# Layer 1 keys and values from one column-tiled product, with the keys brought to their rows through DRAM

**Profiler page.** How to read it: one execution, slowest core, us unless ns; L and a number is a source line. 1 busy time by engine, 2 the same in 40 slices (tenths; PEclk the granted TensorE clock), 3 DMA queues, 4 the chain that set the end, 5 groups by cost and what they waited for, 6 DMA issues and landing times.

```text
span 1903.7 us, 55010 instructions
## 1 busy us (share of the span) xinstructions
PE 1840.5 (97%) x18660; PEld 1696.0 (89%) x18660; DVE 1518.9 (80%) x6787; ACT 1538.4 (81%) x5586; POOL 1294.2 (68%) x1328
## 2 busy tenths in 40 slices
PE   5999999999999999999999999999999999999974
PEld 4899999999999999999999999999999999999963
DVE  6768888888888888888888888888888888878764
ACT  4688888888888888888888888888888888888864
POOL 3547776767776767777766777766777776777654
PEclk9999999999999999999999999999999999999997
DMA  6434444444444444454434454444444444444332
GB/s 208 131 84 116 111 119 111 115 110 115 107 118 120 115 107 114 104 123 121 116 99 121 101 125 118 114 102 118 111 118 118 110 107 113 112 116 114 88 83 56
DMA packets 215273, 214.49 MB, mean 113 GB/s; under 512 B 29904, under 2 KB 197456, under 8 KB 214992
## 3 DMA queue, kind: packets, MB, share of 16 engines
q1 hardware_dynamic: 214992, 210.97, 44.5%
HBM read 67.23 MB, written 9.44 MB: 40 GB/s over the span
## 4 chain that ended last, share of the span: by engine, by line
PE 94%; DMA 2%; DVE 1%; ACT 1%; POOL 1%; issue 1%; SPq 0%; ACTq 0%; DVEq 0%; POOLq 0%
PE bank L576 12%; PE bank L577 11%; PE bank L578 11%; PE bank L594 8%; PE bank L590 8%; PE bank L591 8%; PE bank L757 7%; PE bank L770 7%; PE bank L582 4%; PE bank L882 4%; PE bank L895 3%; PE bank L583 3%; PE bank L586 3%; PE bank L654 2%; PE bank L600 2%
## 5 line engine op out<-in xcount | busy, mean ns | idle before, releaser
L2574 ACT ACTIVATE soft<-soft,row_min 128x128 f32<-128x128 f32 x1024 | 397.4, 393 | 16.3 <-DVE row_min L1728 16.0
L2494 ACT ACTIVATE soft<-soft,row_min 128x128 f32<-128x128 f32 x1024 | 397.8, 394 | 9.5 <-DVE row_min L1620 9.1
L235 DVE STREAM_TRANSPOSE turned<-soft 128x512 f32<-128x512 f32 x512 | 349.2, 692 | 9.7 <-POOL soft L3032 4.9
L3032 POOL TENSOR_TENSOR soft<-soft,inv_sum 128x512 f32<-128x512 f32 x256 | 267.1, 1044 | 127.3 <-DVE inv_sum L1628 123.3
L3041 POOL TENSOR_TENSOR soft<-soft,inv_sum 128x512 f32<-128x512 f32 x256 | 264.9, 1045 | 93.0 <-DVE inv_sum L1737 93.0
L1620 DVE CUSTOM_DVE_ANT_0 soft<-bank,relb 128x128 f32<-128x128 f32 x1024 | 231.6, 284 | 64.9 <-PE bank L757 64.5
L1728 DVE CUSTOM_DVE_ANT_0 soft<-bank,winb 128x128 f32<-128x128 f32 x1024 | 226.6, 284 | 16.9 <-PE bank L882 14.5
L2494 ACT ACTIVATION_READ_ACCUMULATOR soft<-soft,row_min 128x1 f32 x1024 | 196.7, 192 | 0.0
L2574 ACT ACTIVATION_READ_ACCUMULATOR soft<-soft,row_min 128x1 f32 x1024 | 195.1, 191 | 0.0
L1691 DVE TENSOR_TENSOR hidS<-hid,hidS 128x1024 fp32r<-128x1024 f32 x64 | 120.5, 1883 | 71.5 <-ACT hidS L2545 68.6
L757 PE MATMUL bank<-kT,qT 64*128 64x128 f32 x2048 | 148.7, 285 | 1.5 <-DVE kT L1600 1.4
(11 more groups left out here) (255 smaller groups left out, 6538.3 us busy)
## 6 DMA issues: line engine op xcount, KB each, us to landing
soft<-turned SPq DMA_DIRECT2D x1024, 128.0 KB, 2.8
tokens<-stats_by_row SPq DMA_DIRECT2D x63, 256.0 KB, 3.3
tokens<-in_x SPq DMA_DIRECT2D x32, 256.0 KB, 3.1
raw<-in_x_t SPq DMA_DIRECT2D x32, 256.0 KB, 2.8
x<-in_x SPq DMA_DIRECT2D x32, 256.0 KB, 3.1
out<-gate SPq DMA_DIRECT2D x63, 128.0 KB, 3.1
tokens<-in_ctx SPq DMA_DIRECT2D x31, 256.0 KB, 2.8
raw<-in_ctx_t SPq DMA_DIRECT2D x31, 256.0 KB, 2.8
```

Of the source, the lines that this page charges most:

```text
L235: return eng.transpose(turned[:, slot, :, s % 2, :, :].rearrange("p j h b -> p h j b"), soft[:, s, :, :].rearrange("p h (j a) -> p h j a", ...
L2494: last = act.activation(soft[:, s, h, :], soft[:, s, h, :], ACT.Exp, bias=row_min[:, s, h:h + 1], scale=-1.0, accum_out=row_sum[:, s, h:h ...
L2574: last = act.activation(soft[:, s, h, :], soft[:, s, h, :], ACT.Exp, bias=row_min[:, s, h:h + 1], scale=-1.0, accum_out=row_sum[:, s, h:h ...
L3032: pool.tensor_tensor(soft[:, m % NS0, :, :], soft[:, m % NS0, :, :], inv_sum[:, m % NS0, :].unsqueeze(2).broadcast_to([P, QUAD, SEQ]), ALU ...
```

**Starting point.**

| what | before |
|---|---|
| time, median of 3 runs | 1902.74 us |
| the three runs | 1901.43, 1903.72, 1902.74 us |
| profiled execution: its own time, and its span | 1903.72 us (the second run), 1903.7 us |
| TensorE busy (matmul) | 1840.5 us, 97% |
| VectorE busy | 1518.9 us, 80% |
| ScalarE busy | 1538.4 us, 81% |
| GpSimd busy | 1294.2 us, 68% |
| mean granted TensorE clock | 0.992 |

**Reference program.**

```python
def layer0(q, ctx):                      # x, ctx_1024: [64, 128, 256]
    qh, kh, vh = heads(_ln(q) @ Wq), heads(_ln(ctx) @ Wk), heads(_ln(ctx) @ Wv)   # 16 heads of 64
    p = softmax((qh @ kh.T + rel_bias[idx]) / 8)
    x = q + (p @ vh) @ fc_w.T + fc_b
    return x + gelu(_ln(x) @ W1.T + b1) @ W2.T + b2

def layer1(query, ctx):
    q = heads(query @ Wq + bq)           # 16 heads of 16
    k = ctx @ Wk + bk                    # one head of 16
    v = ctx @ Wv + bv                    # one head of 16
    probs = softmax(where(window, q @ k.T / 4, -1e9))
    attn = (probs @ v) @ Wo + bo
    gate = silu(concat([attn, query]) @ Wg + bg)
    out = attn * gate + query * (1 - gate)
    x_hat = out * rsqrt(mean(out * out) + 1e-6) * rms_w
    return x_hat - mean(x_hat, over the tokens)
```

**Modification.**

`kv_k` and `kv_v` become one call, `kv`, whose weight has 16 columns of keys and 16 of values in each of the four column tiles. `kv_turn` copies the keys with their bias into `key_rows` and transposes the whole tile. `keys_out` stores the keys to DRAM in four pieces, `keys_in` reads them back twice, into the even and the odd rows of `kpar`, which is zero elsewhere. The queries' weight columns are permuted to suit, and the values stand once in the middle of their padded tile. All engines' lists of calls are in a new order, and the PSUM banks are handed on in other rings.

```diff
-            def kv_k(g, bank, *drains):
+            def kv(g, bank, *drains):
...
                 for k in range(KD):
-                    last = pe.matmul(bank[:, 0:TOK], wkv1[:, k, 0:P], src[:, k, :], start=(k == 0), stop=(k == KD - 1))
-                last.then_inc(sem["kv_k"], 1)
-
-            def kv_v(g, bank):
...
-                for k in range(KD):
                     of_block = src[:, k, :].rearrange("p (b j a) -> p j b a", b=GROUP, j=NB)
                     for j in range(NB):
-                        last = pe.matmul(bank[j * BLOCK:(j + 1) * BLOCK, TOK:TOK + GROUP * BLOCK], wkv1[:, k, P:P + HP],
+                        last = pe.matmul(bank[j * BLOCK:(j + 1) * BLOCK, 0:GROUP * BLOCK], wkv1[:, k, :],
                                          of_block[:, j, :, :], start=(k == 0), stop=(k == KD - 1), skip_group_check=True)
-                last.then_inc(sem["kv_v"], 1)
+                last.then_inc(sem["kv"], 1)
...
+            def keys_out(g):
+                if not there(g):
+                    return
+                till.wait_ge("kv_turn", g + 1)
+                if g >= 1:
+                    till.wait_ge("keys_in", 32 * g)
+                for j in range(NB):
+                    sp.dma_start(t["key_rows"][:, :, j, :],
+                                 key_rows[j * BLOCK:j * BLOCK + HD, :, :, :].rearrange("p b j a -> p (b j) a")).then_inc(
+                        sem["keys_out"], 16)
+
+            def keys_in(g):
+                if not there(g):
+                    return
+                if g == 0:
+                    till.wait_ge("filled", 1)
+                else:
+                    till.wait_ge("scores1", GROUP * g)
+                till.wait_ge("keys_out", 16 * NB * (g + 1))
+                rows_of = t["key_rows"].rearrange("e c j a -> e (c j a)").unsqueeze(0).broadcast_to([NT1, HD, TOK])
+                for i in range(2):
+                    sp.dma_start(kpar[i:P:2, i, :], rows_of).then_inc(sem["keys_in"], 16)
...
             def scores1(g, b, bank, *drains):
...
-                till.wait_ge("kv_out", g + 1)
+                till.wait_ge("keys_in", 32 * (g + 1))
...
             def kv_turn(g, bank):
...
-                for i in range(2):
-                    dve.tensor_scalar(kpar[:, i, :].rearrange("p (b j a) -> p b j a", b=GROUP, j=NB),
-                                      bank[:, 0:TOK].rearrange("p (b a j) -> p b j a", b=GROUP, j=NB), bk1[:, 0:1],
-                                      parity[:, i:i + 1], ALU.add, ALU.mult)
-                dve.transpose(v_twice[:].rearrange("p b e -> p (b e)"), bank[:, TOK:TOK + GROUP * BLOCK]).then_inc(
-                    sem["kv_turn"], 1)
+                of_bank = bank[:, 0:GROUP * BLOCK]
+                dve.tensor_scalar(key_rows[:], of_bank.rearrange("p (b a j) -> p b j a", b=GROUP, j=NB), bk1[:, 0:1], None,
+                                  ALU.add)
+                dve.transpose(by_key[:].rearrange("p b e -> p (b e)"), of_bank).then_inc(sem["kv_turn"], 1)
...
             def kv_out(g):
...
-                dve.tensor_tensor(vpad[:, g % NK1, :, 0:3:2, :], v_twice[:].rearrange("p b (i e) -> p b i e", i=2),
-                                  bv1[:].unsqueeze(1).unsqueeze(1).broadcast_to([P, GROUP, 2, HD]), ALU.add).then_inc(
+                dve.tensor_tensor(vpad[:, g % NK1, :, 1, :], by_key[:, :, HD:HP],
+                                  bv1[:].unsqueeze(1).broadcast_to([P, GROUP, HD]), ALU.add).then_inc(
```

The start of the DMA list, and TensorE's calls around `kv` in the loop of after:

```diff
+            tokens_c(0)
             tokens_x(0)
+            weight_in(SOFT0, t["wq_t"][0:P, :])
             cols_in()
-            weight_in(SOFT0, t["wq_t"][0:P, :])
             weight_in(SOFTT0, t["wq_t"][P:2 * P, :])
-            tokens_c(0)
...
+                scores1(r - 2, 1, (ring_d[(r + 1) % 2], ring_a[r % 2], ring_d[r % 2], ring_c[(r + 2) % 3]), (("min0",
+                    8 * r + 2),), (("o_lo", 4 * r),), (("min0", 8 * r + 3),), (("min0", 8 * r + 4),))
+                pv1(r - 2, 0, 0, banks[1], ("q_out", 4 * r + 3))
+                kv(r, ring_a[(r + 1) % 2], ("x1", r))
+                pv1(r - 2, 0, 1, banks[1])
```

**After the run.** Change in run time: -2.6%.

The changed kernel takes 1854.1 us (median of 4 runs, 1852.83 to 1856.25) against 1903.23 us for the kernel before (median of 4 runs, 1901.43 to 1906.44): 0.9739 of it, with a 95% interval of 0.9727 to 0.975. In the profiled execution the span is 1851.4 us and the execution's own time 1853.23 us. For the kernel before, the table ahead gives the second run's time to the profile, whose span is 1903.7 us. No record says which run it was, and in every run with both numbers the time is 1.7 to 3.3 us above the span, so 1903.72 us is hardly its time.

What follows compares the result with a forecast made beforehand. The prediction took TensorE to bound the kernel where the change acts. It summed 1902.7 - 27.5 (key product) - 2 (start) + 3 (bank hazards) = 1876 us and predicted 1875 us, range 1864 to 1888 us.

Steps and rivals of the forecast that it cites:

- What bounds it: Middle stage: TensorE is the limit, busy 598.60 of 600 us; only the first and last stretch have gaps.
- The key product: Layer 1, per group of two batches: four TensorE instructions of 256 columns go, 0.86 us, 27.5 us over 32 groups.
- The way through DRAM: Six added DMA transfers per group store and read back layer 1's keys; landing in about 2.8 us, off the path.
- The orders: All call orders new: context tokens loaded first may give 2 us at the start; bank hazards may cost 3 us.
- bank hazards: New PSUM bank conflicts in the middle or at the end may cost 3 us.

**Why the prediction missed.**

**What bounds it.** The forecast said that TensorE is the limit in the middle of the kernel. Right: it is busy 598.81 of 600 us after, as it was 598.60 before. That there are gaps only in the first 60 and the last 64 us was not so: in the 60 us ahead of the last 64, TensorE of the kernel before is busy 53.31 us.

**The key product.** The forecast took 0.86 us per group, 27.5 us in all, off the span. The size was right: a spare product of the same size put into the changed kernel cost 0.86 us per group and 26.3 us. That it "should come off the span" because TensorE has no idle time in the middle was right only in the new order. With the merged product in the old order the kernel took 1899.1 us, 4 us less than before. Over the 26 groups of the loop 22.6 us should have gone, and 7.5 went. TensorE idled 8.0 us more there (11.0 us, 3.0 before), most of it waiting for layer 0's softmax and for the DMA transfers that bring its probabilities into place; its steps between full-array products took 6.5 us more; and the end of the kernel took 5 us more. A busy share of 82% on VectorE did not mean that its chain of work had room. The longer steps may come from the new addresses that the change gave the tiles; the merged product was not tried in the old order at the old addresses.

**The way through DRAM.** The forecast put the six key transfers off the path. Right: TensorE has no wait for keys in the middle of the changed kernel, and leaving the transfers out of the old-order kernel changed it from 1899.1 to 1897.5 us.

**The orders.** This is the step that failed. The forecast gave the new orders 2 us at the start and took 3 us off again for bank hazards, a net loss of 1 us. In fact they carry 23 us where a product of the key product's size is put back, and 45 us without it. The main cause of the measured 49 us is two things together: the key product is gone (0.87 us per group, 26 to 28 us), and the new orders of calls keep TensorE fed and change its tiling less often. The kernel with the merged product in the old order (1899.1 us) and the changed kernel (1854.1 us) differ in orders and bank rings alone, with all tiles at the same addresses: 45 us.

In the loop these are 1.04 us per group, 56.41 against 55.37. A product on a part of TensorE's array is called tiled here, one on the whole of it full-array, and a stretch is a run of tiled products between full-array ones. The new order has five stretches per group where there were eight, each costing 0.19 us of changing over: 0.57 us, about 15 us over the 26 groups of the loop. Waits that are gone are 0.31 us, and shorter steps between full-array products 0.18 us. With three stretches split again by moving three calls, and nothing else, the changed kernel took 1879.3 us; 0.57 to 0.60 of its 0.99 us per group are the stretches, and the rest is a wait for a bank that the edit brought in. Ahead of the loop the new orders saved 7 us and behind it 14 us; in the first 60 us TensorE is busy 43.33 us, and 37.26 in the old order. The changes of tiling could have been read before: in the trace of the kernel before, the step from a full-array product to a tiled one is 0.21 us and to another full-array one 0.12 us, and the two loops show how often each comes.

The two parts do not add up. The product taken away in the old order (with the tiles at their new addresses) brought 4 us; the new order with a product of the same size put back took 1880.4 us, 23 us under before; both brought 49 us. The stretches were tried by a run of their own; the shares of the waits, the start and the end were read from traces, and which calls of the new orders bring them was not tried.

**What to carry to other kernels.**

Where TensorE is full, count the changes between full-array and tiled products in its order of calls as well as the products: here a stretch more cost 0.19 us, and a full-array product put between two calls of the same tile shape cost 0.32 us more than between full-array ones. Work taken off a full engine comes off the time only if the chain that feeds it has as much room, and a share of busy time of that chain's engine does not tell: here VectorE was busy 82%, and in the old order most of the product's worth was lost. Look for products that just barely do not wait. A hand-made order fits one set of durations, so a change that alters them is judged together with an order made for it.

**What the runs showed that was not expected.**

With the large tiles moved back to the SBUF addresses of the kernel before, and the same instructions otherwise, the changed kernel went from 1854.1 to 1836.4 us. Most products of the kernel are on the whole array and in reduced form (on the high and low parts of float32 values). The mean step from one of them to the next, over 20 groups of each trace:

| | old addresses | new addresses |
|---|---|---|
| old order | 119.1 ns (the kernel before) | 120.0 ns (merged product) |
| new order | 116.9 ns (the changed kernel, tiles moved back) | 119.4 ns (the changed kernel) |

So neither the addresses nor the order alone sets the step. What in the addresses matters was not tried and stays open. At the old addresses a group of the new order takes 1.92 us less than before (56.75 - 54.83). That is 0.48 us more than the product (0.87 us) and the three stretches (0.57 us) explain; the new addresses take about that much back (55.37 - 54.83 = 0.54 us). So in the changed kernel product and stretches seem to explain the whole gain of a group, but a gain of the new order in the step of the products and a loss of about the same size by the new addresses are hidden in it.
